# A decoder layer on one core: an order of steps for each engine, and the last batch in halves and in three tiles plus one

## The diff under test

Each engine except TensorE gets a list of its own: the common positions plus a small shift by kind of step (order_of), while TensorE keeps the unshifted list. Nearly all positions of the common list are set anew; batch 2's cross tiles lie 1.9 apart instead of 2.9, and the last unit's products and turn lie directly behind the last score piece. For the last batch, o_full, w_out, norm1 and x1T are done in two halves of two tiles, and the second layer norm with its maximum first for three tiles (stats2_most, norm2_most) and then for the last alone. TensorE issues matmuls whose results nobody reads (spin, 512 columns each, bf16): 22 inside the list of steps, 14 ahead of the maximum of x, 3 ahead of the turn of the quantised x, 8 ahead of the down projection.

```diff
         HEADS_AT, O_TURN = 9.2, 2.2
-        O_FULL, W_OUT, NORM1, X1T = 1.2, 1.6, 2.19, 0.87
+        O_FULL, W_OUT, NORM1, X1T = 1.56, 1.6, 2.19, 0.87
         EVERY, C_EXP, C_SUM, C_PT, C_OUT = 2.9, 1.43, 2.0, 3.9, 5.3
         LAST_EXP, LAST_SUM, LAST_PT, LAST_OUT = 0.86, 1.3, 2.45, 3.35
-        NORM2 = 2.7
+        NORM2 = 3.43
 
         def order():
             at = [(n, "scores", n) for n in range(FILLS)]
             at += [(3 * p + 2.9, "mask", p) for p in range(PAIRS)]
             for u in range(UNITS):
                 c = PER_U * u + HEADS_AT
-                at += [(c, "heads_a", u), (c + 1, "heads_b", u), (c + O_TURN, "o_turn", u)]
+                if u == UNITS - 1:
+                    c = PER_U * (u + 1) + 0.1
+                    at += [(c, "heads_a", u), (c + 0.1, "heads_b", u), (c + 0.2, "o_turn", u)]
+                else:
+                    at += [(c, "heads_a", u), (c + 1.0, "heads_b", u), (c + O_TURN, "o_turn", u)]
             for b in range(B):
-                a = PER_B * (b - 1) + 0.6
+                a = PER_B * (b - 1) + -0.61
                 if b == 0:
                     a = -60
                 if b <= 1:
                     at += [(a, "xT", b)]
-                    at += [(a + 1.3 + t, "qkv", T * b + t) for t in range(T)]
-                    at += [(a + (5, 5.2)[b], "v_copy", b), (a + 5.0, "qk_stats", b), (a + 7.2, "qk_norm", b),
-                           (a + 8.7, "split_a", b), (a + 10.2, "split_b", b)]
+                    at += [(a + 1.3 + (1, 1.0)[b] * t, "qkv", T * b + t) for t in range(T)]
+                    at += [(a + (5, 5.2)[b], "v_copy", b), (a + (5.0, 5.0)[b], "qk_stats", b), (a + (7.2, 7.92)[b], "qk_norm", b),
+                           (a + (8.7, 8.61)[b], "split_a", b), (a + (10.2, 10.2)[b], "split_b", b)]
                 if b == 0:
                     at += [(a + 2.4, "half_stats", 0), (a + 3.4, "half_norm", 0), (a + 5.1, "half_split", 0)]
                     at += [(a + 9, "bound_in", 0), (a + 10.4, "bound", 0), (a + 11, "turn", 0), (a + 11.2, "turn", 1),
                            (a + 11.4, "guard", 0)]
-                    at += [(1.5 * j - 5.6, "turn", j) for j in range(2, HP)]
+                    at += [(1.5 * j - 5.9, "turn", j) for j in range(2, HP)]
                 elif b == 1:
-                    at += [(a + 12, "bound_in", b), (a + 14.2, "bound", b), (PER_B * b - 0.1, "guard", b)]
+                    at += [(a + 12.0, "bound_in", b), (a + 14.2, "bound", b), (PER_B * b - 0.1, "guard", b)]
                 else:
                     a = PER_B * (b - 1)
                     at += [(a - 7.3, "xT", b)]
-                    at += [(a - 6.1 + 1.3 * t, "qkv", T * b + t) for t in range(T)]
-                    at += [(a - 1.4, "qk_stats", b), (a + 0.4, "qk_norm", b), (a + 4.7, "v_copy", b),
+                    at += [(a - 6.1 + 0.94 * t, "qkv", T * b + t) for t in range(T)]
+                    at += [(a - 0.86, "qk_stats", b), (a + 0.11, "qk_norm", b), (a + 4.7, "v_copy", b),
                            (a + 1.6, "split_a", b), (a + 2.9, "split_b", b), (a + 4.4, "bound_in", b),
                            (a + 6.3, "bound", b), (PER_B * b - 0.1, "guard", b)]
                 a = PER_B * b + PER_B - PER_U + HEADS_AT + O_TURN + O_FULL
                 if b == B - 1:
-                    a = PER_B * b + PER_B + 7.6
-                    at += [(a, "o_full", b), (a + 1.6, "w_out", b), (a + 3.6, "norm1", b), (a + 3.7, "x1T", b)]
-                    first, every, steps = a + 5.1, 1.0, (0.1, LAST_EXP, LAST_SUM, LAST_PT, LAST_PT + 0.1, LAST_OUT)
+                    a = PER_B * b + PER_B + 4.57
+                    for half in range(2):
+                        c = a + 1.0 * half
+                        at += [(c, "o_full_half", half), (c + 0.88, "w_out_half", half), (c + 3.6, "norm1_half", half),
+                               (c + 4.42, "x1T_half", half)]
+                    first, every, steps = a + 5.1, 1.0, (0.65, LAST_EXP, LAST_SUM, LAST_PT, LAST_PT + 0.1, LAST_OUT)
                 else:
                     at += [(a, "o_full", b), (a + W_OUT, "w_out", b), (a + W_OUT + NORM1, "norm1", b),
                            (a + W_OUT + NORM1 + X1T, "x1T", b)]
-                    first, every = a + W_OUT + NORM1 + X1T + 1.4, EVERY
-                    steps = (0.4, C_EXP, C_SUM, C_PT, C_PT + 0.1, C_OUT)
+                    first, every = a + W_OUT + NORM1 + X1T + 1.4, (EVERY, 1.9)[b == B - 2]
+                    steps = (0.62, C_EXP, C_SUM, C_PT, C_PT + 0.1, C_OUT)
                 for t in range(T):
                     n, c = T * b + t, first + every * t
                     at += [(c, "cross", 2 * n), (c + steps[0], "cross", 2 * n + 1), (c + steps[1], "cross_exp", n),
                            (c + steps[2], "cross_sum", n), (c + steps[3], "pT", 2 * n),
                            (c + steps[4], "pT", 2 * n + 1), (c + steps[5], "cross_out", n)]
                 c = first + every * (T - 1) + steps[5]
-                at += [(c + 0.1, "stats2", b), (c + NORM2, "norm2", b)]
-            at += [(-54.9 + 0.1 * n if n < 2 else -54 + 0.25 * n if n < PREP_ACT else 0.7 + 1.2 * (n - PREP_ACT),
+                if b == B - 1:
+                    at += [(c - every + 0.05, "stats2_most", b), (c - every + 1.1, "norm2_most", b)]
+                at += [(c + 0.01, "stats2", b), (c + (NORM2, 1.4)[b == B - 2], "norm2", b)]
+            at += [(-54.9 + 0.1 * n if n < 2 else -54 + 0.25 * n if n < PREP_ACT else 0.7 + 1.55 * (n - PREP_ACT),
                     "prep", n) for n in range(PREP)]
             for n in range(FPREP):
-                at += [(PER_B * (B - 1) + 0.7 + 3 * n, "fw_quant", n), (PER_B * (B - 1) + 2.6 + 3 * n, "fwT", n)]
-            return [(kind, n) for _, kind, n in sorted(at)]
-
-        ORDER = order()
+                at += [(PER_B * (B - 1) + 0.7 + 4.23 * n, "fw_quant", n), (PER_B * (B - 1) + 3.05 + 4.23 * n, "fwT", n)]
+            return at
+
+        AT = order()
+
+        def order_of(shifts):
+
+            moved = sorted((c + (shifts.get(kind, 0) if c > -20 else 0), kind, n) for c, kind, n in AT)
+            return [(kind, n) for _, kind, n in moved]
+
+        DVE_SHIFTS = {"o_turn": 0.21, "w_out": -0.21, "cross_out": -0.11, "norm2": -0.34, "qkv": 0.19, "qk_stats": -0.07, "qk_norm": -0.14, "split_b": -0.29}
+        ACT_SHIFTS = {"xT": 0.17, "qkv": -0.19, "qk_norm": -0.55, "split_a": -0.51}
+        POOL_SHIFTS = {"mask": -0.39, "cross_sum": 0.11, "stats2": 0.28, "qk_stats": -0.06}
+        ORDER = order_of({})
...
-            for kind, n in ORDER:
+            for kind, n in order_of(POOL_SHIFTS):
...
+                elif kind == "w_out_half":
+                    pool.wait_ge(half_var1, n + 1)
+                    cols = slice(2 * n, 2 * n + 2)
+                    pool.tensor_tensor(rstd1[:, cols], mv1[:, cols, 1], neg_half[:, 0:2], ALU.pow).then_inc(half_rstd1, 1)
+                elif kind == "stats2_most":
+                    pool.wait_ge(most_var2, 1)
+                    pool.tensor_tensor(rstd2[:, 0:T - 1], mv2[:, 0:T - 1, 1], neg_half[:, 0:T - 1],
+                                       ALU.pow).then_inc(most_rstd2, 1)
...
+            for kind, n in order_of(ACT_SHIFTS):
...
+                elif kind == "o_full_half":
+                    act.wait_ge(half_full_psum, n + 1)
+                    if n == 0:
+                        act.wait_ge(wout_psum, B - 1)
+                    nc.scalar.activation(o_full[:, n * 2 * P:(n + 1) * 2 * P], bank("o_full_half", n)[:, 0:2 * P],
+                                         copy).then_inc(half_full_ready, 1)
+                elif kind == "x1T_half":
+                    act.wait_ge(half_x1T_psum, n + 1)
+                    if n == 0:
+                        act.wait_ge(s2_psum, 2 * T * (B - 1))
+                    nc.scalar.activation(x1T[:, n * 2 * P:(n + 1) * 2 * P], bank("x1T_half", n)[:, 0:2 * P],
+                                         copy).then_inc(half_x1T_ready, 1)
...
+            def residual1_half(half):
+
+                tile = T * (B - 1) + 2 * half
+                dve.wait_ge(half_out_psum, half + 1)
+                v.tensor_tensor(X[:, tile:tile + 2, :], bank("w_out_half", half)[:, 0:2 * P].rearrange("p (t d) -> p t d", t=2),
+                                X[:, tile:tile + 2, :], ALU.add).then_inc(half_res1, 1)
+                dve.wait_ge(half_res1, half + 1)
+                variance(stat1, mv1, x_views(B - 1)[2 * half:2 * half + 2], LN_EPS, 2 * half).then_inc(half_var1, 1)
...
+            for kind, n in order_of(DVE_SHIFTS):
...
+                elif kind == "norm1_half":
+                    dve.wait_ge(half_rstd1, n + 1)
+                    normalise(x_views(B - 1)[2 * n:2 * n + 2], mv1, rstd1, 2 * n).then_inc(half_x1, 1)
+                elif kind == "stats2_most":
+                    dve.wait_ge(res2_ready, NT - 1)
+                    variance(stat2, mv2, x_views(n)[0:T - 1], LN_EPS).then_inc(most_var2, 1)
```

(107 more changed lines are left out.)

## What the kernel has to compute

```python
q, k, v = split(x @ W_qkv, 3); q, k = layernorm(q, q_scale), layernorm(k, k_scale)   # 16 heads of 8
attn = softmax(where(future, min, q / sqrt(8) @ k.T)); x = layernorm(x + (attn @ v) @ W_out)
# cross attention: 8 heads of 64, a context of 77 rows
x = layernorm(x + softmax((x @ Wq) @ (ctx @ Wk).T / 8) @ (ctx @ Wv) @ Wo + bo)
# feed-forward of 352, with fake quantisation to 8 bits of weights and activations;
# the scale of xq and of h is one maximum over the whole tensor (all four batches)
xq = quant(x); h = quant(silu(xq @ Wg.T) * (xq @ Wu.T)); x = layernorm(x + h @ Wd.T)
```

## Baseline

| | before |
|---|---|
| time, median of 3 (lowest to highest) | 313.0 us (311.0 to 313.9) |
| profiled execution: its own time, its span | 310.82 us, 309.1 us |
| busy in the span | PE 69%, DVE 62%, ACT 54%, POOL 33% |
| chain of waits, by engine | PE 34%, DVE 21%, ACT 8%, issue 8%, POOL 4% |
| mean granted TensorE clock | 0.843 |

### One profiled run, no edit

How to read it: one execution, slowest core, us unless ns; L and a number is a source line. 1 busy time by engine, 2 the same in 40 slices (tenths; PEclk the granted TensorE clock), 3 DMA queues, 4 the chain that set the end, 5 groups by cost and what they waited for, 6 DMA issues and landing times.

```text
span 309.1 us, 4627 instructions
## 1 busy us (share of the span) xinstructions
PE 212.4 (69%) x1529; PEld 119.8 (39%) x1529; DVE 191.4 (62%) x566; ACT 167.4 (54%) x268; POOL 103.2 (33%) x160
## 2 busy tenths in 40 slices
PE   0677987694969996968986859987538651742410
PEld 0345762132334654433544434455325541311310
DVE  0488669425955566866655686654535837596972
ACT  1174666587666768457767345874101410975343
POOL 6030135233540535414363224344210423340231
PEclk9999997598698999589999778999955995785555
DMA  4700134993292000097000000000000000000022
GB/s 134 209 0 3 41 86 122 124 197 108 48 171 56 2 1 2 1 173 102 0 2 2 1 0 2 0 2 0 0 4 0 0 0 0 0 2 0 1 68 68
DMA packets 37460, 13.38 MB, mean 43 GB/s; under 512 B 25859, under 2 KB 37051, under 8 KB 37435
## 3 DMA queue, kind: packets, MB, share of 16 engines
q1 hardware_dynamic: 36680, 12.51, 19.4%
q10 hardware_dynamic: 755, 0.55, 0.6%
HBM read 4.45 MB, written 2.31 MB: 22 GB/s over the span
## 4 chain that ended last, share of the span: by engine, by line
PE 34%; DVE 21%; ACT 8%; issue 8%; POOL 4%; POOLq 0%; DVEq 0%; ACTq 0%
PE avb L1153 6%; PE banks L1285 6%; PE banks L1098 6%; PE banks L1267 4%; PE ring L1142 4%; DVE X L697 3%; ACT PT L520 3%; DVE stat L691 3%; PE banks L1253 2%; DVE hmaxs L1019 2%; PE ring L1267 1%; DVE QK L1027 1%; POOL rstd L462 1%; POOL rstd L498 1%; DVE mv L685 1%
## 5 line engine op out<-in xcount | busy, mean ns | idle before, releaser
L520 ACT ACTIVATE PT<-ring 128x1024 f32<-128x1024 f32 x64 | 64.9, 1022 | 42.8 <-PE ring L1142 42.8
L436 POOL TENSOR_SCALAR_AFFINE_SELECT PT<-PT 128x256 f32<-128x256 f32 (+1 forms) x96 | 46.6, 518 | 35.3 <-ACT PT L523 35.3
L1153 PE MATMUL avb<-PT,v_aug 128*32 128x128 f32 (+3 forms) x512 | 48.0, 498 | 1.8 <-POOL PT L436 1.8
L1142 PE MATMUL ring<-QK 51*128 51x384 bf16 (+3 forms) x256 | 36.5, 327 | 5.8 <-ACT PT L520 5.0
L467 POOL TENSOR_TENSOR s<-s,srec 128x616 f32<-128x616 f32 x12 | 14.6, 1217 | 42.7 <-DVE srec L971 42.7
L1142 PEld LDWEIGHTS ring<-QK 51*128 51x128 bf16 x256 | 10.7, 95 | 37.2 <-ACT PT L520 17.4
L1153 PEld LDWEIGHTS avb<-PT,v_aug 128*32 128x32 f32 x512 | 14.4, 118 | 22.4 <-issue 17.3
L1285 PE MATMUL banks<-VO,late 128*128 128x128 f32 (+1 forms) x120 | 18.6, 308 | 4.1 <-ACT late L605 4.1
L523 ACT ACTIVATE PT<-ring 128x512 f32<-128x512 f32 x32 | 19.1, 598 | 0.3 <-PE ring L1142 0.3
L1285 PEld LDWEIGHTS banks<-VO,late 128*128 128x128 f32 (+1 forms) x120 | 16.5, 214 | 6.4 <-ACT late L605 6.0
L1267 PE MATMUL banks<-A,late 128*128 128x308 f32 x52 | 18.6, 472 | 0.0
(11 more groups left out here) (186 smaller groups left out, 440.2 us busy)
## 6 DMA issues: line engine op xcount, KB each, us to landing
X<-in_x_dram SPq DMA_DIRECT2D x4, 256.0 KB, 7.3
VO<-vo_d SPq DMA_DIRECT2D x4, 256.0 KB
out_dram<-X SPq DMA_DIRECT2D x4, 256.0 KB, 2.3
vo_d<-late SPq DMA_DIRECT2D x2, 308.0 KB
vo_d<-s SPq DMA_DIRECT2D x2, 308.0 KB
QK<-NS SPq DMA_TRANSPOSE x24, 3.4
wk_sb<-in_L_xattn_Wk_dram SPq DMA_DIRECT2D x1, 256.0 KB, 8.0
wv_sb<-in_L_xattn_Wv_dram SPq DMA_DIRECT2D x1, 256.0 KB, 8.6
```

The lines of the kernel that those rows point to most:

```text
L436: last = pool.affine_select(out=v, in_=v, pattern=[[0, v.shape[1]], [1, P]], compare_op=ALU.is_ge, fill=0.0, base=0, channel_multiplier=-1)
L520: nc.scalar.activation(PT[:, s % NPT, 1024 * r:1024 * r + w], ring[:, n % 2, 0:w], ACT.Exp).then_inc(probs_ready, 1)
L1142: last = pe.matmul(ring[:, n % 2, 512 * a + col:512 * a + col + S - kt * P], QK[at, b % 2, 1, j, kt * P:(kt + 1) * P], QK[at, b % 2, 0, j, ...
L1153: last = pe.matmul(avb[32 * j:32 * j + 32, kt * P:S], v_aug[:, b % 2, kt, h * VW:h * VW + 32], PT[:, (2 * u + j // 2) % NPT, col:col + S - ...
```

## Expected

Behind the last unit's attention products, one dependent chain through all engines was taken to set the end, with no engine full. The terms summed to 8.5 us off 313.0, giving 304.5 us, range 298 to 309.5.

## Measured

Faster: a run takes 7.1% less time than it did.

| | before | after |
|---|---|---|
| time, median of 6 on the same chip | 310.85 us | 288.9 us (285.4 to 292.65) |
| ratio, 95% interval | | 0.9286 (0.9242 to 0.933) |
| profiled execution: its own time, its span | 310.82 us, 309.1 us | 290.35 us, 288.6 us |
| mean granted TensorE clock in it | 0.843 | 0.885 |

The kernel became about 22 us faster.

The account below looks back on a forecast made before the run.

Parts of the forecast that it names:

- the order among the scores: In attention, the orders of the single engines were counted to save 1 us.
- the end of attention: Batch 2's cross tiles closer, last unit ahead of the remainder: up to 3 us could go, counted at 1.5 us.
- The halves: Last batch, turn to first cross product: 9.8 us becomes about 6.8, saving 3, with the same GpSimd power for a half.
- the three tiles plus one: From the last residual add to the end of the maximum: 4.8 us, one tile alone about 2.8, saving 2.
- the fillers: Keep TensorE from pausing: first twelve down products take about half of 1.48 us; with turn and first gate products, 1 us.
- The counter-case: At slow clock fillers end 2 to 3 us after their data, score loop stretches 5 us: 314 us; chance of slower 0.04.

## Looking back

### Why the prediction was wrong

The forecast was 304.5 us from a count of 8.5 us; the kernel takes 288.9 us, 22 us less. The direction was right. What failed is the size of the attention order: it was counted at 1 us for the order among the scores, and 1.5 us for the end of attention. The halves, the three tiles plus one and the fillers, counted at 6 us together, gave 8.1 (310.06 to 301.97 us with them alone). Another 2.15 us of the miss lie in the starting time, 313.0 us of three executions where six gave 310.85.

**The main cause is the new positions of attention's steps, among the scores and behind the last one, for all engines together.** With the new tail but the old positions the kernel took 301.97 us, and with the new positions, one list for all engines, 289.1 us: 12.9 us where 2.5 were counted (in the two profiles, 8.6 of it up to the last exponential). The step that failed is "the orders of the single engines in attention I count at 1 us". It put a token on the visible novelty, a list for each engine, and did not price the new positions of the common list at all. The runs show the weight in the positions: own lists changed nothing that can be told from noise (289.1 without them, 288.9 with them; 301.97 and 303.08 us on the old positions). A microsecond for them, as counted, is not excluded: by the ratios to before, 0.9341 and 0.9286, it would be 1.7 us on the new positions.

**The place could be read before the result, the price only roughly.** In the profile before, TensorE idled 29.1 of 182.4 us of scores, and its waits for a step whose data another engine had not finished were listed: 4.1 us for the quantised weights of the feed-forward, 3.7 for the normalised heads, 3.5 for X after the first norm, 3.4 for the cross output. The diff moves those steps, among others: the weight steps from 3 to 4.23 apart, and the turn of the normalised heads and what follows it 0.36 further behind the heads. After the change the waits for weights, heads and cross output are 0.9, 1.8 and 0.7 us, that for X is gone, and the idle time in the scores is 20.4 us. But the list of waits does not give the price by itself: the four fell by 11.3 us and the idle time by 8.7, as other waits grew. With the new positions and one list for all engines, X still waited 2.4 us and the cross output 1.9, and the kernel took 289.1 us all the same. Moving two kinds of steps alone, the weights and the chain behind the heads' turn, in the old order gave 4.2 us (301.97 to 297.75), while the idle time in the profile fell by only 0.2 us.

**The clock took a part of it.** The same score instructions, in the new kernel and in the one without fillers, equally idle at 20.5 us, kept TensorE busy 152.8 us with about 35 us at half clock (1.2 GHz) and 148.8 with about 24. From before to after the score stretch lost 9.15 us: 8.7 of idle time, and about 2 by 5 us less at half clock, less some 1.6 us of batch 2 work that moved in. Between old and new positions, with the new tail and one list in both, the profiles show idle time falling by only 3.8 us and time at half clock by 16, worth about 6. The better clock was in all executions of these two kernels, four each (mean 0.899 to 0.908 with the new positions, 0.885 to 0.891 with the old), but how the 12.9 us divide between waits and clock stays open, and so does whether the closer order causes the better clock. Of the 12.9 us, the two steps moved later gave 4.2 and the end of attention 3.8 to 5.4 (by medians, and by ratios to before), so, if the parts add up, some 3 to 5 us belong to the other positions, the earlier projections and the spacing of the context preparation among them, and weren't separated.

**The end of attention** was counted at 1.5 us, after discounting 3 us for the work that had to fit elsewhere. Undoing it alone, with batch 2's cross tiles and norm and the last unit at their old places, cost 3.8 us (292.66). In the profiles the last products then start 6.44 us behind the last exponential instead of 2.08, 4.4 us more. The discount is not borne out: the score stretch was 170.0 us without the moved work and 173.2 with it, but 169.3 in the kernel without fillers, which has the moved work there too, so its cost lies within the spread of executions. Another microsecond is that of batch 2's norm on VectorE, which stood in front of the last heads and now stands behind them: between the two turns TensorE had 1.70 us before and 0.68 after. That step was not in the count.

**The halves** were counted at 3 us. From the turn of the heads to the first cross product 9.77 us became 5.97, 3.8 less, fillers included. Without fillers that stretch is 7.44 us, so of the 3.8 the halves themselves gave 2.3 and the clock 1.5. The power on GpSimd, counted as the same for a half, took 0.69 and 0.72 us instead of 1.01. The term was near, in part by luck: the clock made good what the halves lacked.

**Three tiles plus one** was counted at 2 us. From the end of the last cross output to the end of the maximum it is 2.99 instead of 4.81 us: 1.8 less, as forecast.

**The fillers** were counted at 1 us, in the feed-forward. There they did nothing for the product times: the first two gate products took 1.04 us (1.03 before), the first twelve down products 1.48 us in both (only the twelve behind them were faster, 24 in 2.54 us instead of 2.95), and from the first gate product to the end it is 45.6 us against 45.5; only the way from the maximum to the first gate product shortened, 6.07 to 5.65 us. Their worth lies in the last batch's cross attention, which the prediction gave them nothing for. There half of full clock was granted for 15 us before and never after; without fillers the clock in the tail was 0.81, the four products of the first output half took 1.23 us instead of 0.71, and the kernel took 291.13 us, 2.2 more by the medians and 3.7 by the ratios to before. The Trainium skill, page "TensorE: Matmul & The Clock Gate", section "HAM oscillation — how this bites in real kernels", tells of a kernel whose pauses between short bursts make TensorE fall back to the low rate again and again. The trace of the tail without fillers agrees: two cross products took 0.68 us behind others without a pause, and 1.23 us behind a pause of 2.28. For the scores no run here shows the cause.

**The counter-case**, fillers that end after their data and a stretched score loop, did not come. The ten fillers ended within a tenth of a microsecond of the norm that they cover, at full clock, and the score loop got shorter in spite of batch 2's closer tiles. The only ones that ran at half clock, the eight ahead of the down projection, took 3.60 us, and the first down product still started 4.21 us after the product that spreads the second scale, as against 4.19 before.

### What to carry to other kernels

When a diff sets the places of steps in a list that in-order engines go through, sum the waits of the fullest engine by step in the profile before, and ask of each moved step whether its data would now be there: 15 us of such waits were listed here and 1 us was counted. Their sum says where to look and not how much is gained, as other waits grow when these go: here 11.3 us of them went, and 8.7 us of idle time. Price a filler by the granted clock of the stretch behind it, in products that lie on the chain: it paid in the last batch's cross attention, not in the feed-forward, where VectorE set the pace (behind the 24 down products TensorE waited 3.4 us for it). Before you subtract a cost for work moved into a full stretch, compare it with the spread of that stretch between executions, here 4 us.

### What the runs showed of the hardware

The same instruction stream, the scores of the new kernel and of the one without fillers, ran 169.3 us in one execution and 173.2 in another, with the same 20.5 us of idle time; the difference lay in TensorE's busy time and went with its mean granted clock, 0.93 and 0.90. The six executions of the new kernel spread over 7 us (285.4 to 292.65), the fastest with a mean clock of 0.913. So a single profile of such a kernel can misstate a stretch by 4 us. Ahead of the down projection eight fillers did not lift the first twelve products behind them above half clock: they took 1.48 us with and without them. The next twelve did gain: the 24 took 2.54 us with the fillers and 2.95 without.
